# Other pairs, other issue points for the accumulating DMAs, and other engines for the inverse sums

**Profiler page.** The page is one execution under the profiler, slowest core; times in us unless marked ns, Lnnn a source line. Parts: engine busy times, 40 slices in busy tenths (PEclk is TensorE's granted clock), DMA queues, the critical chain, the costliest instruction groups (busy, mean ns, idle before and its releaser), DMA issues. The chain is left out here.

```text
span 932.4 us, 10317 instructions; the slowest of 8 cores (897.3 to 932.4 us)
## 1 busy us (share of the span) xinstructions
PE 759.2 (81%) x3144; PEld 439.3 (47%) x3144; DVE 559.6 (60%) x1599; ACT 434.4 (47%) x774; POOL 571.4 (61%) x516
## 2 busy tenths in 40 slices
PE   8969186979597949795979498959795979899888
PEld 6849042535253525453545254535453535445664
DVE  7785274757475737573757265746664666563655
ACT  6511154454364536362636264635452636453554
POOL 2401659594858576866776586848684858682330
PEclk6898588999799979897999798979898898999998
DMA  8001966758675865577567747584849575740000
GB/s 242 31 1 28 280 171 182 215 145 245 188 201 154 212 189 170 181 205 238 172 181 195 247 115 238 128 292 128 237 118 291 140 202 138 236 124 1 1 1 13
DMA packets 30370, 150.92 MB, mean 162 GB/s; under 512 B 4977, under 2 KB 5560, under 8 KB 19018
## 3 DMA queue, kind: packets, MB, share of 16 engines
q1 hardware_dynamic: 21610, 116.70, 36.5%
q0 software_dynamic: 8704, 33.56, 20.3%
HBM read 111.18 MB, written 5.51 MB: 125 GB/s over the span
## 5 line engine op out<-in xcount | busy, mean ns | idle before, releaser
L988 POOL TENSOR_TENSOR k_zw<-k_first,k_second 128x1024 f32<-128x1024 f32 x192 | 454.3, 2528 | 0.0
L1054 PE MATMUL bank<-k_zw,k_table 128*128 128x512 f32 x768 | 394.0, 625 | 29.0 <-DVE k_zw L1391 18.9
L1239 ACT ACTIVATE bank_twin<-k_zw 128x1024 f32<-128x1024 f32 x192 | 196.2, 1026 | 285.8 <-POOL k_zw L988 229.2
L1391 DVE SCALAR_TENSOR_TENSOR k_zw<-k_zw,bank_twin 128x1024 f32<-128x1024 f32 x192 | 231.1, 1210 | 73.2 <-ACT bank_twin L1239 72.7
L1054 PEld LDWEIGHTS bank<-k_zw,k_table 128*128 128x128 f32 x768 | 137.5, 198 | 140.9 <-issue 106.7
L995 POOL DMA_DIRECT2D k_zdma<-k_first x32 | 39.6, 1237 | 210.0 <-DMA k_zdma<-rows_twice 210.0
L1054 PE MATMUL bank<-k_zdma,k_table 128*128 128x512 f32 x256 | 138.3, 646 | 0.0
L1123 PE MATMUL bank<-ident,k_pr 128*128 128x128 f32 x150 | 32.3, 325 | 109.0 <-ACT k_pr L1266 109.0
L1123 PEld LDWEIGHTS bank<-ident,k_pr 128*128 128x128 f32 x150 | 22.2, 166 | 140.1 <-issue 140.1
L1417 DVE RECIPROCAL k_rinv<-k_rsum 128x1 f32<-128x1 f32 x64 | 9.7, 154 | 129.2 <-ACT k_pr L1266 129.2
L1391 DVE SCALAR_TENSOR_TENSOR k_zdma<-k_zdma,bank_twin 128x1024 f32<-128x1024 f32 x64 | 77.4, 1210 | 5.3 <-ACT bank_twin L1239 5.3
(11 more groups left out here) (317 smaller groups left out, 968.7 us busy)
## 6 DMA issues: line engine op xcount, KB each, us to landing
k_second<-rows_all SPq DMA_DIRECT2D x48, 1024.0 KB, 7.8
k_zdma<-rows_twice SPq DMA_DIRECT2D x32, 1024.0 KB, 5.4
k_zdma<-k_first POOLq DMA_DIRECT2D x32, 1024.0 KB, 8.1
k_table<-in_table SPq DMA_DIRECT2D x8, 2048.0 KB, 13.9
k_first<-rows_all SPq DMA_DIRECT2D x16, 512.0 KB, 5.4
rows_all<-k_abt SPq DMA_DIRECT2D x16, 256.0 KB, 6.1
rows_twice<-k_abt SPq DMA_DIRECT2D x16, 64.0 KB, 6.5
wtab<-in_w_tables SPq DMA_DIRECT2D x1, 288.0 KB, 3.2
```

What stands on the lines that cost most here:

```text
L988: G.tensor_tensor(zw[:, i % RING], first[:, n % 2], second[:, i % len(BY_POOL)].unsqueeze(1).broadcast_to([P, 2, S]), ALU.add).then_inc(s[ ...
L1054: T.matmul(KV[:], table[:, hd % 2, jp, :], sums_of(n, x % TWINS)[:, jp % 2], start=jp == 0, stop=jp == JT - 1).then_inc(s["product"], 1)
L1239: A.activation(k["twin"][x % 2][:], sums_of(n, i), ACT.Exp).then_inc(s["exp"], 1)
L1391: V.scalar_tensor_tensor(sums_of(n, i).rearrange("p h t -> p (h t)"), sums_of(n, i).rearrange("p h t -> p (h t)"), -SHIFT, k["twin"][x % 2 ...
```

**Starting point.**

| | before |
|---|---|
| time, median of 3 runs | 932.51 us (927.72 to 934.46) |
| the profiled execution's own time | 934.16 us |
| its span (slowest core; others from 897.3) | 932.4 us |
| busy: TensorE (PE), DVE | 759.2 us (81%), 559.6 us (60%) |
| busy: POOL, ACT | 571.4 us (61%), 434.4 us (47%) |
| hardware queue, accumulating queue | 116.70 MB, 33.56 MB |
| their share of the 16 DMA engines' span | 36.5%, 20.3% |

**Task.**

```python
q = (x @ Wq).reshape(b, n, HEADS, DIM) * DIM ** (-0.5)
kv_scores, indices = _pk(x, Wq_pk, pk_keys)   # top 16 of 64 + 64 keys, softmax over the best 16 sums
k = jnp.einsum('bnhk,bnhkd->bnhd', kv_scores, keys_table[ind])
v = jnp.einsum('bnhk,bnhkd->bnhd', kv_scores, values_table[ind])
sim = jnp.einsum('bihd,bjhd->bhij', q, k)
attn = jax.nn.softmax(jnp.where(causal, sim, neg), axis=-1)
out = jnp.einsum('bhij,bjhd->bhid', attn, v)
```

**Patch.** Pairs 5, 7, 12 and 14, not 3, 6, 10 and 13, are summed by DMA. POOL issues the first half's DMA at pair 2 of the turn itself, not at pair 14 of the turn before, and the second half's at pair 9, not 6; the sums of candidates move from pair 14 to 13. The rows that are accumulated onto are fetched once the last of the two pairs has been multiplied, so that this wait is now for pair 7 or 14, before for 6 or 13. POOL no longer splits the inverse sums. DVE writes the inverses three times into a zeroed tile, TensorE turns that (f32, at step 29 of the turn before use) and ACT and DVE split the turned rows by two copies to bf16 and two subtractions. The spreading runs at step 6, not 8, and the keys are scaled at step 8, not 9.

```diff
-BY_DMA = (3, 6, 10, 13)
+BY_DMA = (5, 7, 12, 14)
...
-            def inverse_pieces(n):
-
-                j = n % 2
-                pool.wait_ge(s["zinv"], n + 1)
-                if n >= 2:
-                    pool.wait_ge(s["zrow"], n - 1)
-                pch.link(G.tensor_copy(zp[:, j, 0], zi[:, j, :]))
-                pch.link(G.tensor_tensor(zleft[:, 0], zi[:, j, :], zp[:, j, 0], ALU.subtract))
-                pch.link(G.tensor_copy(zp[:, j, 1], zleft[:, 0]))
-                pch.link(G.tensor_tensor(zleft[:, 1], zleft[:, 0], zp[:, j, 1], ALU.subtract))
-                G.tensor_copy(zp[:, j, 2], zleft[:, 1]).then_inc(s["zpieces"], 1)
...
             combine(1)
-            inverse_pieces(0)
-            sum_by_dma(0, 0)
             for n in range(N):
                 for x in range(TWINS):
                     if n + 1 < N:
                         if x == 3:
                             offsets(n + 1)
-                        if x == 12:
-                            inverse_pieces(n + 1)
-                        if x == 14:
-                            sum_by_dma(n + 1, 0)
-                    if x == 6:
+                    if x == 2:
+                        sum_by_dma(n, 0)
+                    if x == 9:
                         sum_by_dma(n, 1)
-                    if x == 14 and n + 2 < N:
+                    if x == 13 and n + 2 < N:
                         combine(n + 2)
                     if x in BY_POOL:
                         sum_pair(n, x)
...
             def zinv_row(m):
 
-                pe.wait_ge(s["zpieces"], m + 1)
+                pe.wait_ge(s["zinv"], m + 1)
+                if m:
+                    pe.wait_ge(s["prob"], 4 * m)
+                T.transpose(X[:, 0:P], zi[:, m % 2, :], ident[:]).then_inc(s["zrow"], 1)
+
+            def zinv_spread(m):
+
+                pe.wait_ge(s["zleft"], 2 * m + 2)
                 if m:
                     pe.wait_ge(s["added"], 4 * m)
-                T.transpose(Y16[:, 0:P], zp[:, m % 2].rearrange("p a t -> p (a t)"), identb[:]).then_inc(s["zrow"], 1)
-
-            def zinv_spread(m):
-
-                pe.wait_ge(s["zrcopy"], m + 1)
                 for x in range(TT):
                     last = T.matmul(Y[:, x * P:(x + 1) * P], selz[:, x, :], zr[:], start=True, stop=True)
...
                         if jp == LAG:
-                            zinv_row(m)
-                        if jp == LAG + 2:
                             zinv_spread(m)
...
+                    if jp == 29:
+                        zinv_row(n)
...
             def zr_copy(m):
 
                 act.wait_ge(s["zrow"], m + 1)
-                A.activation(zr[:], Y16[:, 0:P], ACT.Copy).then_inc(s["zrcopy"], 1)
+                if m:
+                    act.wait_ge(s["zbcast"], m)
+                A.activation(zr[:], X[:, 0:P], ACT.Copy).then_inc(s["zrcopy"], 1)
+
+            def zr_copy_left(m):
+
+                act.wait_ge(s["zleft"], 2 * m + 1)
+                A.activation(zr[D:P], X[D:P, 0:P], ACT.Copy).then_inc(s["zrcopy"], 1)
...
+            def left_of_inverse(m, part):
+
+                rows = slice(D, P) if part == 0 else slice(3 * P // 4, P)
+                e.wait_ge(s["zrcopy"], 2 * m + part + 1)
+                V.tensor_tensor(X[rows, 0:P] if part == 0 else zr[rows, :], X[rows, 0:P], zr[rows, :], ALU.subtract).then_inc(s["zleft"], 1)
...
+                    if jp == 30:
+                        left_of_inverse(n, 0)
+                    if jp == 31:
+                        left_of_inverse(n, 1)
                     if m >= 0:
-                        if jp == LAG + 3:
+                        if jp == LAG + 2:
                             scale_keys(m)
```

More of the change, by code:

```diff
@@ L247, in front @@
         wpk, keys = wk[:, :, 0:D], wk[:, :, D:]
-        selz32 = sb("selz32", [3 * TT, TT, P])
+        selz32 = sb("selz32", [P, TT, P])
         causal = sb("causal", [P, P])
@@ L468, in _ @@
             pool.wait_ge(blank, 1)
-            G.tensor_copy(mem["selz"][0:3 * TT], selz32[:]).then_inc(masks, 1)
+            G.tensor_copy(mem["selz"][:], selz32[:]).then_inc(masks, 1)
             pool.wait_ge(masks, 2)
@@ L825, in memory_turns @@
         zsum = sb("zsum", [P, TT])
-        zi = sb("zi", [P, 2, TT])
+        zi = sb("zi", [P, 2, P])
         kvs = sb("kvs", [P, S])
-        zleft = sb("zleft", [P, 2, TT])
-        zp = sb("zp", [P, 2, P // TT, TT], BF16)
         zr = sb("zr", [P, P], BF16)
@@ L839, in memory_turns @@
         s = {x: sem(x) for x in (
-            "xturned", "xhigh", "xlow", "zpieces", "zinv", "pool", "scores", "sscopy",
+            "xturned", "xhigh", "xlow", "zinv", "zleft", "pool", "scores", "sscopy",
             "ranked", "cands", "offsets", "zexp", "fin", "abturned", "abcopy", "added_z", "exp", "weight",
@@ L1057, in query @@
             def query(n):
-                if n:
-                    pe.wait_ge(s["prob"], 4 * n)
+                pe.wait_ge(s["zleft"], 2 * n + 2)
                 hd, b = n // B, n % B
@@ L1185, in _ @@
             for g in range(N * JT - LAG, N * JT):
-                if g == N * JT - LAG:
-                    zinv_row(N - 1)
                 if g == N * JT - 1:
@@ L1298, in _ @@
                                 copy_query(m)
-                            zr_copy(m)
                         for it, at in enumerate(ATT):
@@ L1304, in _ @@
                                 att_copy(m, it)
+                    if jp == 29:
+                        zr_copy(n)
+                    if jp == 31:
+                        zr_copy_left(n)
                     if n + 1 < N:
@@ L1311, in _ @@
                         copy_scores(n + 2)
-            zr_copy(N - 1)
             copy_kv(N - 1)
@@ L1384, in inverse @@
                 e.wait_ge(s["zexp"], TT * (n + 1))
-                V.reciprocal(zi[:, n % 2, :], zsum[:]).then_inc(s["zinv"], 1)
+                V.reciprocal(zi[:, n % 2].rearrange("p (b c) -> p b c", c=P // TT)[:, 1:TT, 0:TT],
+                             bcast(zsum[:].unsqueeze(1), [P, TT - 1, TT])).then_inc(s["zinv"], 1)
+            def left_of_inverse(m, part):
+                rows = slice(D, P) if part == 0 else slice(3 * P // 4, P)
+                e.wait_ge(s["zrcopy"], 2 * m + part + 1)
+                V.tensor_tensor(X[rows, 0:P] if part == 0 else zr[rows, :], X[rows, 0:P], zr[rows, :], ALU.subtract).then_inc(s["zleft"], 1)
             def weights(x):
@@ L1404, in scale_values @@
                 V.tensor_tensor(vp[:], VP(m)[:, 0:TT * D].rearrange("p (t d) -> p t d", t=TT),
-                                bcast(zi[:, m % 2, :].unsqueeze(2), [P, TT, D]), ALU.mult).then_inc(s["vready"], 1)
+                                bcast(zi[:, m % 2, P // TT:P // TT + TT].unsqueeze(2), [P, TT, D]), ALU.mult).then_inc(s["vready"], 1)
             def att_peak(m, it):
@@ L1443, in _ @@
                 ch.add(V.memset(ks[half * D:(half + 1) * D, 1 - half, :], 0.0))
-            ch.add(V.memset(zp[:, :, 3:, :], 0.0))
+            ch.add(V.memset(zi[:], 0.0))
             for step, i in RANK:
@@ L2103, in _layout @@
     io["table"] = rows.transpose(3, 2, 0, 1, 4, 5).reshape(P, H * JT * P)
-    io["tile_sel"] = np.tile(np.broadcast_to(np.eye(TT, dtype=np.float32)[:, :, None], (TT, TT, P)), (3, 1, 1))
+    io["tile_sel"] = np.zeros((TT, P // TT, TT, P), np.float32)
+    io["tile_sel"][1:, 0:TT] = np.eye(TT, dtype=np.float32)[None, :, :, None]
+    io["tile_sel"] = io["tile_sel"].reshape(P, TT, P)
     qkv_w = np.concatenate([f["L1_attn_qkv_w"], f["L1_attn_qkv_b"][None]])
```

**After the run.** The kernel now needs 15.0% less time.

The changed kernel takes 790.91 us (median of 4 runs, 783.93 to 795.63) against 930.12 us: a ratio of 0.8501, 95% interval 0.8399 to 0.8603. Ratios are of runs in the faster of two states that the chip shows, and so is the time told for the kernel with extra matmuls, of which one further run, at 915.61 us, was in the slower.

What follows compares the result with a forecast made beforehand. The prediction took TensorE to set the end, stalled once a turn by POOL's wait for replicated rows. 932.5 less 109.0, plus about 10 for remaining waits and about 10 for crowded transfers and handoffs, gave 843 us, range 812 to 885.

Steps and rivals of the forecast that it cites:

- TensorE sets the pace and loses 109.0 us in front of the last attention transposes of its turns: In the turns TensorE sets the end; waiting for ACT at attention transposes costs it 109.0 us, 7.3 us in 15 turns.
- 932.5 less 109.0: Whole kernel: the starting time of 932.5 us, less TensorE's 109.0 us of waits in front of the attention transposes.
- About 10 for the waits that stay: At the attention transposes: about 10 us added for remaining TensorE waits, 1.5 us in some seven turns.
- About 10 for transfers that crowd together: In the shorter turns: about 10 us added for transfers crowding together and the new handoffs.
- The way to the other side: Transfers set the pace, POOL's wait moves to ACT at pair 5, copies add 1 to 2 us a turn; near 950 us; slower 0.05.
- the estimate of half a microsecond: ACT and DVE get two small operations each a turn, under half a microsecond apiece, in engines with slack.
- The mechanism: Moving the first half's issue from pair 14 to pair 2 puts 11.55 us of work before POOL's wait.
- The small operations taken from POOL: POOL loses five small operations a turn; the sum gives this no term.

**Why the prediction missed its size.**

The main cause is the place at which POOL issues the accumulating DMAs. POOL works in program order, and before the change it stood at pair 14 of every turn, 7.45 to 16.04 us long, until the rows to accumulate onto had landed; behind it ACT, DVE and TensorE ran dry. With the DMA part of the change alone (other pairs, later issue points, the candidate sums at pair 13) the kernel took 792.69 us, 0.8497 of the time before, as much as the whole change (790.91 us, 0.8501). With the split of the inverse sums alone it took 929.22 us, 0.9956.

- **That TensorE sets the pace and loses 109.0 us in front of the last attention transposes of its turns** was right: that idle time is 0.0 in the profile after, and TensorE is busy for 98% of a turn. Two readings beside it were off, without weight in the sum: the 210.0 us of POOL's waits are not all of this kind, as 36.4 of them stood at pair 6, and the 109.0 us are 14 waits of 7.8 us on average, not 15 of 7.3.
- **The sum "932.5 less 109.0" is where the prediction failed.** It priced TensorE's idle time at its length alone. An idle TensorE also loses its clock: during one stall of 13 us the granted clock fell from 1.00 to 0.50, and stayed there for 6 us of work behind it. Without stalls TensorE's busy time fell from 759.2 to 720.5 us, a second gain of 38.7 us on the slowest cores (30.3 on the average of the eight) that the sum lacks. That it is a cost on the path was shown by filling the wait of the kernel before with idle matmuls: on the average of the eight cores TensorE's wait stayed (103.2 us with its filling, 103.5 without), its own busy time fell by 22.9 us, and the span by 24.0; the kernel's time fell by 27 us (ratio 0.9706, 0.9637 to 0.9775). The rest of the 30.3 is not shown by a run; in that one some waits were filled too little, and four transposes behind one of them took 1.11 us, not 0.66.
- **"About 10 for the waits that stay"** was too much. POOL's waits for those rows total 4.5 us, where 4.5 us were forecast in each turn of the long kind, and TensorE has none at its transposes. The estimate let POOL come to pair 2 by its own work alone, 11.55 us. In fact it now also stops at pair 13 until DVE has ranked the keys of the turn after the next (102.4 us in all, before 32.2): in one turn of the profile after 5.01 us, so that 16.1 us pass before the issue (429.34 to 445.46 us), as long as the worst wait of 16.04 was. That this is why the rows have landed by then is read from the trace and not tested.
- **"About 10 for transfers that crowd together"** was also too much, though they do crowd: the accumulations took 9.1 us to land (8.1 before) and the DMA engines were 78% to 88% busy in two turns of 37.7 and 37.4 us. Nearly all of it hides behind TensorE.
- **The way to the other side**, by which the wait would only move to ACT at the first pair that the DMA sums, did not come about: ACT waited 1.1 us in all for those sums on the slowest core, 0.3 to 5.8 us on the eight. The new copies and subtractions took 0.26 to 0.31 us each, within the estimate of half a microsecond, and cost no time: 790.91 us with them, 792.69 without.
- **The mechanism credited the first half's issue with nearly everything.** With only that issue put back the kernel took 875.85 us, so up to 85 of the 139 us hang on it; that run kept pairs 5 and 7, and POOL waited 91.7 us for the rows, where with pairs 3 and 6 and only the second half moved it waited 76.3. With the first half moved alone the gain was 117 us, with the second half and the candidate sums moved alone 85 us, against 140 for both. The prediction gave the second half no gain; in fact either move does a large part of the work by itself, because either shortens the same stall of TensorE.
- **The small operations taken from POOL** were rightly given no term: alone they brought 3 us, and POOL's wait grew from 210.0 to 226.5 us.

Together, the two added terms (20 us) and the missing 38.7 us are 59 us; the forecast of 843 us was 52 us above the measured 790.91. The 7 us between them are the distance of the profiled execution, 783.93 us, from that median.

**What to carry to other kernels.**

An engine that issues a DMA which must wait for another DMA blocks everything that stands behind it in its program (here POOL, for 173.6 us at one issue a turn); place the issue as late as its first use allows, and put ready work ahead of the wait. When a stall of TensorE goes away, price it by its idle time and by the work behind it that ran at the lower clock: here 109.0 and 38.7 us on the slowest cores, 103.3 and 30.3 on the average of the eight, so about a third on top. Taking work from an engine that is only waiting moves the wait and not the end: POOL waited 226.5 us, not 210.0, and the time stayed at 0.9956.

**What the runs showed of the hardware.**

Matmuls whose results nobody uses made the kernel before faster: 359 of them (718 records), 82.3 us of TensorE's time put into its waits, took 27 us off. The granted clock took two levels in these runs, 1.00 and 0.50, with values between only where a stretch holds both; four 128x128 transposes took 0.60 us at the one and 1.09 us at the other. And with all eight cores at work, TensorE 98% busy in the turns shown, the clock of the changed kernel stayed at 1.00 on each of them from 200 to 700 us.
